# Pairwise bilinear products: the last load of w in two transfers of 116 and 12 rows, one more boundary between loads, and a first store cut in two

## The edit

`W_LOADS` names the fields after which one load of w ends and the next begins. The change adds a boundary after fields 16 and 17, so that the load that was the last (1792 KB) becomes one of 448 KB and one of 1344 KB. That last load, all 128 rows of it before, is issued as two transfers, rows 0 to 115 and rows 116 to 127, on one semaphore, for which TensorE waits to reach 32. In the first tile, fields 0-3, stored together before, are stored as 0-1 and 2-3.

```diff
-W_LOADS = [(0, 1), (2, 3), (6, 7), (10, 11), (14, 15), (29, 30)]
+W_LOADS = [(0, 1), (2, 3), (6, 7), (10, 11), (14, 15), (16, 17), (29, 30)]
...
-FIRST_TILE_FIELDS = [range(0, 4), range(4, 6), range(6, 9), range(9, 13), range(13, 18), range(18, 31)]
+FIRST_TILE_FIELDS = [range(0, 2), range(2, 4), range(4, 6), range(6, 9), range(9, 13), range(13, 18), range(18, 31)]
...
+        LAST_LOAD_SLICES = [(0, 116), (116, 128)]
...
             for n in range(len(W_LOADS)):
                 cols = slice(W_END[n - 1] if n else 0, W_END[n])
-                sp.dma_start(w[:, cols], wt[:, cols]).then_inc(w_landed[n], 16)
+                if n < len(W_LOADS) - 1:
+                    sp.dma_start(w[:, cols], wt[:, cols]).then_inc(w_landed[n], 16)
+                else:
+                    for first_row, end_row in LAST_LOAD_SLICES:
+                        sp.dma_start(w[first_row:end_row, cols], wt[first_row:end_row, cols]).then_inc(w_landed[n], 16)
...
-                            pe.wait_ge(w_landed[n], 16)
+                            pe.wait_ge(w_landed[n], 16 if n < len(W_LOADS) - 1 else 16 * len(LAST_LOAD_SLICES))
```

## The program it belongs to

```
PAIRS = combinations(range(32), 2)            # 496 pairs (i, j), i < j
feature_emb: [4096, 32, 64] f32, W: [496, 64, 64] f32
v_i = feature_emb[:, idx_i, :]
v_j = feature_emb[:, idx_j, :]
proj = einsum('bpe,pfe->bpf', v_i, W)
y = proj * v_j                                # [4096, 496, 64] f32
```

## The kernel as it stood

| | before |
|---|---|
| median of 3 runs | 1334.97 us (1334.63 to 1335.17) |
| the profiled execution: time, span | 1334.19 us, 1332.4 us |
| granted TensorE clock, mean | 0.977 |
| PE busy | 1252.7 us, 94% |
| DVE busy | 1182.0 us, 89% |
| bytes moved by DMA | 562.59 MB, 422 GB/s over the span |
| output written, 31 of the 32 tiles by stores of | 5472, 5472 and 4928 KB |
| median from issue to landing of these stores | 24.8 to 25.5 us |

### Profiler output for the unedited kernel

One profiled execution on the slowest core, in us unless ns is written; L12 is line 12 of the kernel. 1 busy time (PEld: TensorE's weight loads), 2 busy tenths in 40 slices (PEclk: granted clock), 3 DMA queues, 4 the chain that ended last, 5 costly groups with the idle time before them and its releaser, 6 DMA issues.

```text
span 1332.4 us, 12814 instructions
## 1 busy us (share of the span) xinstructions
PE 1252.7 (94%) x5376; PEld 642.2 (48%) x5376; DVE 1182.0 (89%) x1504; ACT 77.6 (6%) x129; POOL 0.7 (0%) x6
## 2 busy tenths in 40 slices
PE   7999999999999999999999999999999999999992
PEld 3554544544545454445444454544455444554541
DVE  5999999988989989899898998989989899998992
ACT  0000000000000000000000000000000000000000
POOL 0000000000000000000000000000000000000000
PEclk9999999999999999999999999999999999999996
DMA  9999999999999999999999999999999999999997
GB/s 394 429 421 440 424 434 421 433 424 435 427 433 433 426 426 431 425 427 432 402 439 424 426 428 413 420 433 410 433 410 440 425 412 436 416 419 425 422 430 312
DMA packets 19786, 562.59 MB, mean 422 GB/s; under 512 B 2193, under 2 KB 2193, under 8 KB 2449
## 3 DMA queue, kind: packets, MB, share of 16 engines
q1 hardware_dynamic: 15120, 528.23, 92.5%
q10 hardware_dynamic: 4608, 33.56, 6.0%
HBM read 41.68 MB, written 520.09 MB: 422 GB/s over the span
## 4 chain that ended last, share of the span: by engine, by line
DMA 46%; PE 41%; DVE 10%; issue 1%; DVEq 0%; ACT 0%
DMA out<-stage 46%; PE slot L275 20%; PE slot L266 19%; DVE stage L313 10%; PE slot L235 1%; DMA x_rows<-x 1%; DVEq L310 0%; DVEq L130 0%; ACT x_turned L213 0%
## 5 line engine op out<-in xcount | busy, mean ns | idle before, releaser
L313 DVE TENSOR_TENSOR stage<-slot,x_rows 128x512 f32<-128x512 f32 (+15 forms) x1504 | 1182.0, 854 | 127.5 <-PE slot L266 78.6
L266 PE MATMUL slot<-w,x_turned 64*128 64x512 f32 (+7 forms) x2432 | 1023.0, 549 | 45.1 <-DVE stage L313 44.6
L275 PE MATMUL slot<-w,x_turned 64*128 64x512 f32 (+7 forms) x2432 | 980.4, 541 | 1.2
L275 PEld LDWEIGHTS slot<-w,x_turned 64*128 64x128 f32 x2432 | 413.2, 189 | 390.0 <-DVE stage L313 237.5
L266 PEld LDWEIGHTS slot<-w,x_turned 64*128 64x128 f32 x2432 | 388.7, 189 | 220.3 <-DVE stage L313 145.7
L213 ACT ACTIVATE x_turned<-slot 128x384 f32<-128x384 f32 (+1 forms) x128 | 76.4, 597 | 1217.4 <-PE slot L235 1217.4
L235 PE MATMUL slot<-identity,x_rows 128*128 128x128 f32 x512 | 84.3, 287 | 8.5 <-DMA x_rows<-x 8.5
L235 PEld LDWEIGHTS slot<-identity,x_rows 128*128 128x128 f32 x512 | 53.8, 141 | 54.3 <-issue 32.4
L213 ACT ACT_TABLE_LOAD x1 | 1.3, 1283 | 1.2 <-PEq L335 1.2
L202 POOL TENSOR_SCALAR_AFFINE_SELECT identity<-identity 128x128 f32<-128x128 f32 x1 | 0.3, 292 | 0.2 <-POOL identity L200 0.2
L200 POOL MEMSET identity<- 128x128 f32 x1 | 0.2, 204 | 0.3 <-POOLq L335 0.3
## 6 DMA issues: line engine op xcount, KB each, us to landing
out<-stage SPq DMA_DIRECT2D x62, 5472.0 KB, 25.5
out<-stage SPq DMA_DIRECT2D x31, 4928.0 KB, 24.8
x_rows<-x ACTq DMA_DIRECT2D x32, 1024.0 KB, 20.2
out<-stage SPq DMA_DIRECT2D x1, 3776.0 KB, 15.1
out<-stage SPq DMA_DIRECT2D x1, 2912.0 KB, 16.4
out<-stage SPq DMA_DIRECT2D x1, 2624.0 KB, 14.2
out<-stage SPq DMA_DIRECT2D x1, 2560.0 KB, 14.8
out<-stage SPq DMA_DIRECT2D x1, 2304.0 KB, 14.8
```

Of the source, the lines that this page charges most:

```text
L266: done = nc.tensor.matmul(lower_slot[:, col:col + cols], x_turned[0:EMBED, PLACE_OF_CHUNK[CHUNK_OF[i]], :], w[0:EMBED, wcol:wcol + cols], ...
L275: done = nc.tensor.matmul(upper_slot[:, col:col + cols], x_turned[EMBED:P, PLACE_OF_CHUNK[CHUNK_OF[i]], :], w[EMBED:P, wcol:wcol + cols], ...
L313: done = nc.vector.tensor_tensor(stage[:, a:a + n], slot[:, col:col + n], x_rows[:, buffer, j * EMBED:j * EMBED + n], MULT)
```

## Expected

The prediction took the DMA engines (92.5% + 6.0% busy) as the bound, the slowest engine deciding; late engine at 1326.7 us, four loaded ones at 1330.1 us, +0.3 us or less, net about nothing: 1335.0 us, range 1331.8 to 1341.0.

## Measured

The kernel needs nearly the same time, 0.26% more.

| | before | changed |
|---|---|---|
| median of 11 runs | 1334.81 us (1334.11 to 1335.17) | 1338.07 us (1337.26 to 1339.15) |
| ratio, 95% interval | | 1.0026 (1.0019 to 1.0034) |
| span of the profiled execution | 1332.4 us | 1337.0 us |
| VectorE waiting for stores | 38.0 us | 52.4 us |

The kernel became 3.3 us slower, 0.26%, by the medians. The two profiled executions took 1334.19 and 1338.79 us, so the views before and after differ by 4.6 us. It moves the same bytes. The first view is the page's DMA queues and the waits of VectorE after, against the earlier trace rows.

A forecast was written before the change was run, and what follows sets the result against it.

The forecast's parts named there:

- the sum: End of the last store: late engine at 1326.7 us, four loaded engines at 1330.1 us; +0.3 us or less.
- the shares: Cut last load: 116 rows go as 29 each on 4 engines, 12 rows on 12 engines.
- which engine would get the extra rows: Cut last load: late engine among the four, +8.5 us, 1343.5 us; slower in all had chance 0.32.
- That puts 8.5 us on the four engines: Cut last load: first 4 engines get 30 rows instead of 8, +22 rows = 236 KB = +8.5 us.
- Twelve engines end at 1321.6 us: Last store before the change: rows of twelve engines land at once at 1321.6 us, the last at 1329.8 us.
- 116 rows by eights: Way to faster in the cut load: last engine spared, -3 us, 1332 us; faster in all had chance 0.23.
- The late engine is spared 3.1 us: Late engine loses 3.1 us of last-load rows, so ends at 1326.7 us instead of 1329.8 us.
- If the late engine is among the four, 1343.5 us: Strongest way to slower: late engine gets the extra rows, +8.5 us; slower in all had chance 0.32.
- if the second latest is, 1338.8 us: Variant of the way to slower: second latest engine is among the four loaded ones, 1338.8 us.
- The last load lands near 37 us: Start of kernel: last w load lands near 28 + 8.5 = 37 us, before the matmuls reading it at 42 us.
- the early store only feeds full queues: First tile: the earlier first store only feeds queues that are full already; no time was put on it.

## Looking back

### Why the prediction was wrong on the sum and right on the shares

The forecast was 1335.0 us, next to no change, in a range of 1331.8 to 1341.0 us. The measured 1338.07 us lies in the range, but that is luck in part: the sum gave +0.3 us, 3.3 us were measured, and the range was wide for the sake of another question, namely which engine would get the extra rows.

The main cause of the measured 3.3 us is the cut of the last load by rows. With the load whole and the rest of the change kept, the kernel took 1334.65 us, as before. The other two parts cost nothing alone either: 1334.67 us with the added boundary, 1334.69 us with the first store cut in two. The cut costs in two ways, and the prediction had only one.

1. *116 rows go as 29 each to 4 engines, 12 rows as 1 each to 12.* Right. The changed kernel has 288 packets more, which leaves 16 engine markers for the two parts, 4 + 12; with a cut at 120 rows there were 295 more, 15 + 8 markers.

2. *That puts 8.5 us on the four engines.* Right in kind, too small for the lateness seen. In the first tile the store of 2624 KB landed 27.9 us after its issue instead of 14.2 us, 13.7 us more; with the load cut evenly it was 16.2 us, so 11.7 us go with the uneven shares. That the bytes on the four engines cost time is shown by the rows' size. With the cut and no boundary, rows of 14.3 KB, the kernel took 1340.37 us; with the boundary, rows of 10.75 KB, 1335.94 us, although the boundary alone changes nothing. Of these 4.4 us some 2.6 us are the slowest engine's: so much longer took the first store that the chain of the profile waits for. That store was also issued 1.9 us later, after a wait of TensorE: without the boundary the load landed so late that TensorE stood still for 1.44 us. Only part of the early lateness reaches the end.

3. *Twelve engines end at 1321.6 us; the four with 8.5 us more end at 1330.1 us, +0.3 us in sum.* This is the step that failed. The 1321.6 us were not the end of the twelve engines' own work. They had waited for the last store, issued at 1309.5 us, and went through it together: by the trace's packets most of them ended the store before it at 1309.6 to 1309.7 us and began on its first row at 1310.4 us. What sets the end is a loop: VectorE refills a place only when the slowest engine has landed its store, and computes and issues from there. From the last store so waited for to the end are 76.8 us in the kernel before and in the changed one. A lateness that an engine takes in the first tile moves, as far as it survives, the whole end. The tail of a profile doesn't give the slack of each engine.

4. *What the prediction lacked.* Beside or within a load cut by rows, rows move slowly for a while, also when every engine has its 8. Cut into 96 and 32 rows, the kernel took 1337.17 us, with the first store whole 1337.12 us: about 2.5 us more than before. By the packets the rows of 10.75 KB took 718 and 749 ns in the median there, 408 ns with the load whole. From 14 to 40 us 10.02 MB moved instead of 11.01 MB; 0.99 MB at 423 GB/s is 2.3 us, nearly the loss. With the cut at 120 rows, where no engine has more than 9 rows, it was 9.76 MB and 1338.01 us. So a deal of "116 rows by eights, which spares the last engine, 3 us gained" would very likely have failed too. In the changed kernel the slow stretch is short: the median of its rows is 409 ns, as with the load whole, and only before 26 us were they slow, and the first store's rows with them (927 ns in the median for those begun from 24 to 26 us, 582 ns later).

5. *The late engine is spared 3.1 us.* No run bore this out; with the cut at 120 rows, which spares one engine 8 rows, nothing was gained. Which engine is late, and whether it is the same one before and after, no view names.

6. *If the late engine is among the four, 1343.5 us; if the second latest is, 1338.8 us.* The second sum is 1 us too high by the prediction's own numbers: 8.5 - 5.7 = 2.8 us more, 1337.8 us. Either lies near the measured time by chance, as far as the runs show: 2.5 us went with an even cut too, where no engine has rows too many, and with the first store whole and the same 30 rows on the same four engines only 1.2 us went.

7. *The last load lands near 37 us, before the matmuls need it; the early store only feeds full queues.* Right on the first in this kernel: by the packets its last row landed at 39.5 us, 2.5 us later than forecast, and TensorE had no wait there. On the second, the early store is free alone and beside an even cut (1337.17 us with it, 1337.12 us without), but perhaps not beside the uneven cut: 1338.07 us with it, 1335.94 us without. The intervals of these two ratios overlap (1.0019 to 1.0034, 1.0004 to 1.0023).

The slowness of the cut rows was not traced to its cause. The Trainium skill ("DMA: Bandwidth & Descriptors", "The descriptor swizzle") says that in a transfer of 128 partitions each engine writes one port of SBUF by itself. If 96 or 120 rows are dealt in order, 6 or 8 to an engine, several engines would then meet at a port. The runs fit that: whole loads were at 408 to 410 ns, but for one in flight beside a smaller load cut into 116 and 12 rows, which had 684 ns. None of them shows a port, though, and no cut was run that keeps engines apart. Also open are the 2.1 us between the changed kernel and the one with its first store whole, and how the price of the slow rows and that of the uneven shares divide the 3.3 us: in the changed kernel 0.56 MB less were moved from 14 to 40 us, 1.3 us, so neither need be all of it.

### What to carry to other kernels

Cut a load by columns, not by rows: a boundary between columns cost nothing (ratio 1.0000), a cut into 96 and 32 of 128 rows 2.5 us for 1344 KB, one into 116 and 12 rows 1.2 to 3.3 us for 1344 KB and 5.7 us for 1792 KB. Count the small marker packets to learn how many engines share a transfer. Where the landing of stores decides when their buffer is refilled, look for a delay of the end in the landing times of the first tile and in the bytes moved per stretch, and don't take the moment at which most engines end for the end of their work.

### What the runs showed of the hardware

A transfer of 116 rows ran on 4 DMA engines, one of 12 on 12, of 120 on 15, of 8 on 8, of 96 and 32 on 16 each, by the counts of packets. Rows of 10.75 KB took 408 to 410 ns in the median when all 128 were one transfer, and 718 to 749 ns when they were cut into 96 and 32. Meanwhile the DMA engines' share stayed near 1.0 and the bytes fell: a busy share does not tell a slow stretch, the bytes do. From 24 to 26 us (the last two numbers are DMA share and GB/s), before and then with the even cut:

```profile
24.00:26.00 2.00, 2.00 (x9) 0.92 (x10) 2.00 (x3) 0.00 (x0) 0.00 (x0) 1.00 1.02 380
```
```profile
24.00:26.00 2.00, 2.00 (x8) 0.89 (x8) 2.00 (x3) 0.00 (x0) 0.00 (x0) 1.00 1.00 237
```

In the changed kernel the GB/s from 20 to 32 us, in 40 slices, read:

```profile
GB/s 461 399 430 399 430 430 381 401 312 335 382 370 394 420 60 352 156 260 104 312 192 316 560 280 488 316 524 456 384 465 416 390 494 335 399 412 387 509 302 509
```

Its low slices lie between 24 and 26.5 us. From 26 us on the four engines' rows of the last load take 404 to 412 ns in the median, up to 38 us, beside the stores on the other engines.

In all eleven kernels one DMA engine was through with the last store 4.1 to 7.5 us after the next, by the packets of the traces, and so set the end.
